# Two gated products, the normalisation, attention and routing between them: from four phases to one program

**Profile.** One profiled execution on the slowest core, in us unless ns is written; L12 is line 12 of the kernel. 1 busy time (PEld: TensorE's weight loads), 2 busy tenths in 40 slices (PEclk: granted clock), 3 DMA queues, 4 the chain that ended last, 5 costly groups with the idle time before them and its releaser, 6 DMA issues. The chain is left out here.

```text
span 2927.1 us, 42261 instructions
## 1 busy us (share of the span) xinstructions
PE 2590.2 (88%) x12424; PEld 2066.3 (71%) x12424; DVE 2060.9 (70%) x2576; ACT 1414.1 (48%) x2402; POOL 1596.2 (55%) x1268
## 2 busy tenths in 40 slices
PE   5479999999999999999999999999879999646998
PEld 5257777777777777777777777777668888545776
DVE  5468898988989888898888988889723222384323
ACT  3236666666666665666666666666622111112111
POOL 1148778787787877788787787877800000020000
PEclk9889999999999999999999999999989999757999
DMA  5455543334453346543335433434242221334221
GB/s 179 127 94 67 81 78 80 73 65 78 79 82 72 64 114 123 80 73 73 79 73 81 71 71 76 78 79 66 45 138 66 69 72 44 103 119 138 70 59 52
DMA packets 280128, 243.94 MB, mean 83 GB/s; under 512 B 24801, under 2 KB 215777, under 8 KB 279857
## 3 DMA queue, kind: packets, MB, share of 16 engines
q1 hardware_dynamic: 280048, 242.93, 37.9%
HBM read 201.06 MB, written 41.81 MB: 83 GB/s over the span
## 5 line engine op out<-in xcount | busy, mean ns | idle before, releaser
L653 POOL TENSOR_TENSOR m_q_acc<-m_q_acc,m_q_mask 128x576 f32<-128x576 f32 x448 | 684.2, 1527 | 322.6 <-ACT m_q_mask L906 275.9
L60 PE MATMUL m_p_in<-m_xn,m_wx 128*128 128x512 f32 x2304 | 565.0, 397 | 50.0 <-DVE m_cv L705 25.8
L60 PEld LDWEIGHTS m_p_in<-m_xn,m_wx 128*128 128x128 f32 x2304 | 428.0, 189 | 146.0 <-DVE m_cv L705 28.5
L705 DVE SCALAR_TENSOR_TENSOR m_cv<-m_p_in,m_cp,m_cv 128x511 f32<-128x511 f32 (+2 forms) x576 | 425.0, 742 | 47.0 <-ACT m_cv L868 33.4
L60 PE MATMUL m_p_ou<-m_ow,m_yt 128*128 128x512 f32 x1536 | 412.4, 420 | 11.4 <-DVE m_yt L733 6.1
L60 PE MATMUL m_p_gate<-m_wg,m_xn 128*128 128x512 f32 x1536 | 377.2, 394 | 5.8 <-ACT m_sg L880 5.8
L901 ACT ACTIVATE m_q_mask<-m_q_w 128x576 f32<-128x576 f32 x448 | 302.5, 675 | 137.7 <-POOL m_q_acc L653 74.9
L60 PEld LDWEIGHTS m_p_ou<-m_ow,m_yt 128*128 128x128 f32 x1536 | 296.6, 200 | 78.3 <-issue 7.4
L714 DVE TENSOR_TENSOR_SCAN m_dec<-m_dab,m_eye 128x1024 f32<-128x1024 f32 x128 | 338.9, 2648 | 0.0
L60 PEld LDWEIGHTS m_p_gate<-m_wg,m_xn 128*128 128x128 f32 x1536 | 285.8, 189 | 68.5 <-ACT m_sg L880 9.8
L906 ACT ACTIVATE m_q_mask<-m_q_mask 128x576 f32<-128x576 f32 x448 | 307.0, 685 | 14.2
(11 more groups left out here) (187 smaller groups left out, 4349.8 us busy)
## 6 DMA issues: line engine op xcount, KB each, us to landing
m_dab<-dat SPq DMA_DIRECT2D x128, 512.0 KB, 14.7
m_raw<-in_wx_dram SPq DMA_DIRECT2D x90, 256.0 KB, 5.2
m_raw<-in_ow_dram SPq DMA_DIRECT2D x64, 256.5 KB, 8.0
xnt<-n_xh SPq DMA_DIRECT2D x32, 512.0 KB, 2.9
m_raw<-in_wg_dram SPq DMA_DIRECT2D x62, 256.0 KB, 3.5
m_q_w<-in_w_dram SPq DMA_DIRECT2D x32, 288.0 KB, 6.4
dq<-m_q_res SPq DMA_DIRECT2D x32, 288.0 KB, 6.1
m_xn<-xnt SPq DMA_DIRECT2D x16, 512.0 KB, 10.4
```

The source lines that it names most:

```text
L60: last = pe.matmul(out, stat(a, k), mov(b, k), start=(n == 0), stop=(n == 3 * kt - 1))
L653: pool.tensor_tensor(q_acc[:], q_acc[:], q_mask[:, j % 2, :, :], ALU.subtract).then_inc(q_add, 1)
L705: dve.scalar_tensor_tensor(out=cv[:, b, j, d:SEQ], in0=p_in[j % 2][:, 0:SEQ - d], scalar=cp[:, j, 3 - d:4 - d], in1=cv[:, b, j, d:SEQ], op ...
```

**Old kernel.**

- median of 3 runs: 2926.01 us (2926.0 to 2929.1)
- profiled execution, its own time: 2928.92 us
- its span: 2927.1 us
- PE / PEld / DVE / ACT / POOL busy: 88% / 71% / 70% / 48% / 55%
- mean granted TensorE clock: 0.954 of full

**Computes.**

```
x  = L0_attn_hidden_states              # (4, 512, 512), so 2048 rows in 16 tiles of 128
xn = layernorm(x)
s  = mamba_like_scan(xn)                # the first 2/3 of the time, not touched
dq = nf4_quant_dequant(w1, w2, w3)      # 1376 x 512, 1376 x 512, 512 x 1376
x  = x + s * silu((silu(xn @ dq1.T) * (xn @ dq2.T)) @ dq3.T)
xn = layernorm(x)
q, k, v = xn @ Wq + bq, xn @ Wk + bk, xn @ Wv + bv        # q summed over 32 heads: 16 numbers a row
o  = softmax_e(q[d] * k[e] / 4) @ v     # per row, 16 x 16 scores
w  = top-2 of softmax(xn @ gate_w.T), scaled to sum 1     # 16 experts of 56 hidden units each
h  = silu(xn @ g.T) * (xn @ u.T) * w[expert]
x  = x + broadcast(o) * silu(h @ d.T)   # 896 hidden units
```

**Modification.**

`ffn_phase` and `attention_phase` go, and `norm_phase` is no longer called for the second normalisation. One function does all in 72 steps: 44 of the gated products and 28 of the experts. In the steps that follow a sequence's last down product, its four tiles are finished and normalised (one a step), then its scores and routing are computed in steps 6 to 9, between the products of the next sequence. Transposes and projections of the rows go through the one PSUM bank `pw`, where weights are transposed and routing weights spread as well. `h` and `ht` have one buffer in place of two, `gs` and `xo` are gone (SiLU writes `h`, the sum is written over `xi`). The expert weights are fetched, and split by ScalarE and GpSimd, in the last sequence of the first products, into the places of weights that have had their last use. Routing weights `wt` lie in what was gate weights.

```diff
@@ -1085,59 +1085,106 @@
-def ffn_phase(nc, S, tag, xnt_dram, hidden, weights, x_dram, s_dram, out_dram, turn, experts=None):
...
+def tail_phase(nc, S, xnt_dram, dq, x_dram, s_dram, x1_dram, xnt1_dram, head, o_dram, wt_dram, expert, out_dram):
+    NSEQ = T // SEQ
+    SEQS = 2 * NSEQ
+    GT = SEQ // P
+    widths = ([min(P, FF - f * P) for f in range(-(-FF // P))], [P] * MT)
+    NF = [len(w) for w in widths]
+    steps = [(s, f) for s in range(SEQS) for f in range(NF[s // NSEQ])]
+    begin = [steps.index((s, 0)) for s in range(SEQS)] + [len(steps)]
+    EXP0 = begin[NSEQ]
+    NORM, ROUTE = 2, 9
...
+        h = sb("h", [P, SEQ])
+        ht = sb("ht", [P, 2, SEQ], F32R)
+        xi, si = (sb(n, [P, 2, DM]) for n in ("xi", "si"))
+        ge = sb("ge", [P, GT, DM])
+        work = sb("work", [P, GT * QK * QK + 5 * GT * QK])
+        xh = sb("xh", [P, 2, DM], F32R)
...
+        x_hat = work[:, 0:DM]
+        sc = work[:, 0:GT * QK * QK].rearrange("p (a d e) -> p a d e", a=GT, d=QK)
+        wts = work[0:EXPERTS, 0:2 * SEQ].bitcast(F32R).rearrange("e (a b t) -> e a b t", a=GT, b=2)
+        mx, m2, one, eq, p2 = (work[:, (GT * QK + i * GT) * QK:(GT * QK + i * GT + GT) * QK].rearrange("p (a d) -> p a d", a=GT)
+                               for i in range(5))
+        wt = wg[0:EXPERTS, :, NF[1]:NF[1] + 2, :]
+        rep = wu[0:EXPERTS, 0, NF[1]:NF[1] + 2, :].rearrange("e a c -> e (a c)")[:, 0:MF]
+        wq = ge[:].rearrange("p a (d h) -> p a d h", d=QK)
...
+        def norm_tile(n):
+            for p in range(NSEQ):
+                c = n - begin[p + 1] - NORM
+                if 0 <= c < GT:
+                    return GT * p + c
+            return None
+        def stage(n, k):
+            for p in range(NSEQ):
+                if n - begin[p + 1] == k:
+                    return p
+            return None
+        def out_tile(n):
+            s, f = steps[n]
+            return GT * (s - 1) + f - 1 if s >= 1 and 1 <= f <= GT else None
...
+        def expert_pieces(n):
+            s, f = steps[n]
+            return range(3 * (f - 2), 3 * (f - 1)) if s == NSEQ - 1 and 2 <= f < 2 + NF[1] else ()
...
+            def load_wt(s):
+                p = s % NSEQ
+                sp.wait_ge(wt_st, 16 * (p + 1))
+                for c in range(GT):
+                    sp.dma_start(wt[:, s % 2, :, c * P:(c + 1) * P].bitcast(F32), wt_dram[GT * p + c]).then_inc(wt_ld[s % 2], 16)
+            def load_rows(t):
+                r, net = t % 2, t // NT
+                after(sp, stored[r], 16 * (t // 2))
+                after(sp, normed, min(t - 1, NT))
+                if net == 1 and t % GT == 0:
+                    sp.wait_ge(o_st, 16 * (t // GT - NSEQ + 1))
+                sp.dma_start(xi[:, r, :], (x_dram, x1_dram)[net][t % NT]).then_inc(in_ld[r], 16)
+                src = (s_dram, o_dram)[net][t % NT]
+                sp.dma_start(si[:, r, 0:src.shape[-1]], src).then_inc(in_ld[r], 16)
+            def store_rows(t):
+                sp.wait_ge(res_ok, t + 1)
+                sp.dma_start((x1_dram, out_dram)[t // NT][t % NT], xi[:, t % 2, :]).then_inc(stored[t % 2], 16)
...
+            sp.wait_ge(wsplit, 5)
+            for s in range(1, SEQS + 1):
+                t0 = GT * (s - 1)
+                if s + 1 < SEQS:
+                    sp.wait_ge(u_done, begin[s])
+                    load_xn(s + 1)
+                if s == NSEQ:
+                    sp.wait_ge(u_done, begin[s])
+                    load_wt(s)
+                if NSEQ <= s < SEQS - 1:
+                    after(sp, w_done, begin[s] - EXP0)
+                    load_wt(s + 1)
+                load_rows(t0)
+                load_rows(t0 + 1)
+                for c in range(GT):
+                    t = t0 + c
+                    if 1 <= c and c + 1 < GT:
+                        load_rows(t + 1)
+                    if s <= NSEQ and c >= 1:
+                        store_xh(t - 1)
+                    store_rows(t)
+                    if s == NSEQ + 1 and c == 0:
+                        store_o(NSEQ - 1)
+                    if s == NSEQ + 1 and c == 1:
+                        store_wt(NSEQ - 1)
+                if s <= NSEQ:
+                    store_xh(t0 + GT - 1)
+                if s < NSEQ:
+                    store_o(s - 1)
+                    store_wt(s - 1)
             for r in range(2):
...
+        @block.gpsimd
+        def _(pool):
+            def expert_load(n):
+                src, buf, _, _ = expert_views(n)
+                pool.dma_start(buf, src).then_inc(e_ld[n % 3], 16)
+            def expert_low(n):
+                _, buf, high, low = expert_views(n)
+                pool.wait_ge(e_hi, n + 1)
+                pool.tensor_tensor(low, buf, high.bitcast(F32), ALU.subtract).then_inc(e_lo, 1)
+                if n + 3 < E:
+                    pool.wait_ge(e_lo, n + 1)
+                    expert_load(n + 3)
+                if n == E - 1:
+                    pool.wait_ge(e_lo, E)
+                    pool.dma_start(rep_raw, S.rep_dram).then_inc(rep_ld, 16)
+            pool.memset(half[:], -0.5).then_inc(var_eps, 1)
+            pool.wait_ge(var_eps, 1)
+            pool.wait_ge(w_lo, W)
+            for n in range(3):
+                expert_load(n)
+            for n in range(len(steps)):
+                p = stage(n, 7)
+                if p is not None:
+                    pool.wait_ge(summed, p + 1)
+                    pool.tensor_tensor(sc, sc, along(vv), ALU.mult).then_inc(with_v, 1)
+                t = out_tile(n)
+                if t is not None and t < NT:
+                    pool.wait_ge(mean_var, t + 1)
+                    after(pool, normed, t)
+                    pool.tensor_scalar(ve[:], mv[:, 1:2], EPS, 1.0, ALU.add, ALU.mult).then_inc(var_eps, 1)
+                    pool.wait_ge(var_eps, t + 2)
+                    pool.tensor_tensor(rstd[:], ve[:], half[:], ALU.pow).then_inc(rstd_ok, 1)
+                for e in expert_pieces(n):
+                    expert_low(e)
...
+            def expert_high(n):
+                kind, f = e_order[n]
+                _, buf, dst, _ = expert_views(n)
+                last = begin[NSEQ - 1] + f
+                act.wait_ge(e_ld[n % 3], 16 * (n // 3 + 1))
+                act.wait_ge(d_done if kind == "d" else u_done, last + 1)
+                act.activation(dst, buf, ACT.Copy).then_inc(e_hi, 1)
...
+            for n, (s, f) in enumerate(steps):
+                w = widths[s // NSEQ][f]
+                if n >= 1:
+                    high(n - 1)
+                act.wait_ge(g_done, n + 1)
+                after(act, lo_ok, n)
+                act.activation(h[0:w, :], pg[n % 2][0:w, :], ACT.Silu).then_inc(silu_ok, 1)
+                t = norm_tile(n)
+                if t is not None:
+                    act.wait_ge(x_turned, t + 1)
+                    after(act, x_st, 16 * t)
+                    after(act, p_mm, t)
+                    after(act, wt_st, 16 * (t // GT))
+                    act.activation(xh[:, 0, :], pw[:], ACT.Copy).then_inc(x_hi, 1)
+                if s == 0:
+                    if f + 1 < NF[0]:
+                        high_weight("g", f + 1)
+                        high_weight("u", f + 1)
+                    high_weight("d", f)
+                p = stage(n, 7)
+                if p is not None:
+                    act.wait_ge(less_max, 2 * p + 1)
+                    act.activation(pr[:], pr[:], ACT.Exp).then_inc(expd, 1)
+                    act.wait_ge(less_max, 2 * p + 2)
+                    act.activation(sc, sc, ACT.Exp, scale=float(QK) ** -0.5).then_inc(expd, 1)
+                if f == 0 and s >= 1:
+                    silu_sums(s - 1)
+                for e in expert_pieces(n):
+                    expert_high(e)
+            high(len(steps) - 1)
+            silu_sums(SEQS - 1)
...
+            def row_stats(t):
+                dve.wait_ge(res_ok, t + 1)
+                dve.bn_stats(stat[:], xi[:, t % 2, :]).then_inc(stats, 1)
+                dve.wait_ge(stats, t + 1)
+                after(dve, rstd_ok, t)
+                dve.bn_aggr(mv[:], stat[:]).then_inc(mean_var, 1)
+            def normalise(t):
+                dve.wait_ge(rstd_ok, t + 1)
+                after(dve, x_turned, t)
+                after(dve, wt_st, 16 * (t // GT))
+                dve.tensor_scalar(x_hat, xi[:, t % 2, :], mv[:, 0:1], rstd[:], ALU.subtract, ALU.mult).then_inc(normed, 1)
+            def low_rows(t):
+                dve.wait_ge(x_hi, t + 1)
+                dve.tensor_tensor(xh[:, 1, :], pw[:], xh[:, 0, :].bitcast(F32), ALU.subtract).then_inc(x_lo, 1)
+            def projected(t):
+                dve.wait_ge(p_mm, t + 1)
+                dve.tensor_tensor(part[:], pw[:, 0:NQ], bias[:], ALU.add).then_inc(part_ok, 1)
+                dve.wait_ge(part_ok, t + 1)
+                dve.tensor_tensor(qkvr[:, t % GT, :], part[:], pw[:, NQ:2 * NQ], ALU.add).then_inc(proj_ok, 1)
...
+            for n, (s, f) in enumerate(steps):
```

(245 more changed lines are left out.)

384 lines of the change are left out of this document (134 added, 250 removed).

**Forecast.** The prediction took TensorE to bound both product stages: 138.5 us removed, less 38 us back and some 4 us for unseen waits, net -96 us, giving 2830 us, range 2806 to 2868.

**Effect.** The edit saved 3.2% of the run time.

| | before | after |
|---|---|---|
| median | 2927.56 us (2926.0 to 2932.98, 4 runs) | 2835.1 us (2830.74 to 2836.91, 4 runs) |
| ratio after to before, 95% interval | | 0.9678 (0.9666 to 0.9691) |
| span of the profiled execution | 2927.1 us | 2832.0 us |
| mean granted TensorE clock | 0.954 | 0.973 |

The account below looks back on a forecast made before the run.

Parts of the forecast that it names:

- slow restart: First group of twelve products after the gap: 4.87 us where later ones take 3.02; merging removes about 2 us.
- unseen waits: Allowance for small waits not seen in the profile: some 4 us back.
- The gap, 138.5 us: Between the two product stages: merging removes 136.5 us without products and about 2 us of restart at half clock.
- Row transposes and projections: On TensorE, four transposes and eight short products per tile between large ones: 1.15 us each, 18 us; 20 with routing transposes.
- Scores hide in VectorE's idle time: VectorE idles 5.5 us of an 8.2 us step; score operations of 1.75, 1.75 and 1.2 us, over three steps, hide.
- Splitting expert weights, 7 us: Where GpSimd splits expert weights and ScalarE waits for it: 7 us back.
- Routing weights, 4 us: Routing weights loaded only when the last gate/up products free their buffer, behind 2 MB of inputs: 4 us back.
- Head weights, 3 us: Cost for the head weights: 3 us back.
- the end, 4 us: At the kernel's end, rows are stored before their buffer is loaded again: 4 us back.
- The other side: ScalarE and VectorE, in program order with single buffers, could stall 72 steps 2 us or more: about 2975 us; slower 0.04.

Follow-up runs that it names:

- short low halves: The changed kernel, with GpSimd's subtraction for the low halves of expert weights covering 8 of 512 columns: 2824.03 us, ratio 0.9636 to the kernel before.

**Why the prediction was right.**

The forecast was 2830 us, 96 us less, by this sum: a gap of 138.5 us goes, 42 come back. Measured were 2835.1 us. The main cause is as forecast: TensorE no longer stands still for the second normalisation, attention and routing. Between the last down product of the first part and the first product of the experts 136.5 us passed before; with that work left out of the four phases 26.5 us stayed, so 110 were the work itself. In the merged program the same work costs TensorE 33 us (593.7 us without it, 626.7 with it, over the same stretch). The gain divides accordingly. Against the 2929.7 us that the kernel before took beside these runs, the change's ratio of 0.9678 is a gain of 94 us: 79 is work that is hidden (left out, it saves 114 us in the phases and 35 in the merged program), and 15.5 is what the boundary was worth (2815.5 us separate and 2800.0 merged, both without the middle).

The terms add up. From the first gate product of this part to the end of the span it took 782.0 us before and 689.3 after, 92.7 less. The gap of 136.5 us and some 2 us of slow restart behind it are gone, and the losses named below sum to 46 (25 for transposes and projections, 7.7, 5.9, 2.4, and 4.9 at the end). The forecast had 38 us of named losses and 4 us for "unseen waits" that no row stood behind: that allowance covered half of what the named terms were short of, and that it did is luck.

Step by step:

- **The gap, 138.5 us.** Right. At 2547.49 us the experts' first product follows the down product before it without a break. But a slow restart, 2 us of this term, has its like in the new kernel, behind the wait for the routing weights (see there).
- **Row transposes and projections, 18 us for 16 tiles, 20 with the routing transposes.** The mechanism was right, the size too small: 1.15 us a tile were forecast; measured were 9.61 us for a step with a tile less 8.16 for one without, 1.45 us a tile and 23 in all, and with the routing transposes (0.46 us, four times) 25. The parts are as forecast (0.36 us of transposes, 0.81 of projections); missing was that the large groups behind a change of shape take 2.87 and 2.85 us to the next start, in place of 2.72.
- **Scores hide in VectorE's idle time.** Right in three of four sequences: there TensorE waits for no result of VectorE in the score steps. In the fourth it does not hold, see next. The forecast's price, 1.75 us for each of the two 128x1024 operations, was a mean that hid the cause: before the change three of the four products for the scores took 1.21 or 1.22 us and one 3.37, while GpSimd multiplied by v.
- **Splitting expert weights, 7 us.** The place and about the size were right (two waits of 1.4 us, one of 2.3 with products of 4.57 us at a granted clock of 0.60 behind it, one of 0.5), but the cause given, that ScalarE waits for GpSimd, was only part of it. With GpSimd's subtractions cut to 8 of 512 columns all these waits went; with the loads left out and the subtractions whole, only the tile waits went, and two score waits of 1.7 and 1.9 us stayed. GpSimd's full operations hold VectorE's, a 128x64 operation of 0.22 us taking up to 1.6 beside a subtraction, and that makes the score steps late. In the tile steps it takes ScalarE's wait for a load; the stretch adds to it. Together 2 x 1.6 + 4.0 + 0.5 = 7.7 us.
- **Routing weights, 4 us.** Right in mechanism, too small: the wait was 2.9 us, but TensorE's clock fell behind it, and with the transfers of the routing weights issued ahead of those of the rows 5.9 us came back. A wait was priced, and not the half clock that follows.
- **Head weights, 3 us; the end, 4 us.** Near: from the first sequence's first gate product to the second's 108.2 us passed after and 105.8 before, 2.4 more, with one more wait of 1.6 us for a split weight in it; that the head weights cause it was not isolated. At the end it is 3.0 us (14.6 us from the last product to the end of the span, 11.5 before) for storing before reloading the same buffer, and another 1.9 that was not forecast (the last two groups of down products took 7.6 us in place of 5.7), since with one `ht` the last down products wait until the ones before have read it (1.62 us of wait).
- **The other side, 2 us of stall in each of 72 steps.** It did not come: a single `h` and `ht` cost nothing in the steps between, as TensorE has 5.4 us of gate and up products between the down product that frees `ht` and the one that needs it again. The buffer was felt only where no product stood between, at the very end.

On the VectorE operations held by GpSimd: the Trainium skill (SBUF — State Buffer, section "SBUF: two separate sides") states that a VectorE operation in a two-port mode, or with two SBUF inputs against a GpSimd operation that reads SBUF, and the GpSimd operation exclude each other for a whole instruction. The trace agrees: the product with v ran on GpSimd from 2518.60 for 2.40 us, and a 128x64 VectorE operation begun at 2518.88 took 2.20 and ended with it, while a single-input reduction beside GpSimd's next subtraction (2521.11) kept 0.22.

**What to carry to other kernels.**

Work that fills a gap of the bounding engine is worth hiding between its products even if it costs that engine something: here 110 us exposed became 33 hidden. Price each inserted group with the change of shape around it, and each wait of TensorE with the clock that may fall behind it. When GpSimd is given bulk work beside VectorE's short two-input operations, count each such operation as long as GpSimd's own; and issue the transfer that gates the next step ahead of bulk loads that nobody waits for yet.

**What the runs showed of the hardware that was not expected.**

- A single short wait can halve TensorE's clock, but its length alone does not decide. In this part of the program the next twelve products took 4.57, 5.46 and 4.60 us, where 2.9 is full clock, after waits of 2.28, 2.94 and 3.34 us (the last with the short low halves; granted clock 0.60, 0.50 and 0.66), and kept full clock after waits of 1.41, 1.70 and 1.92 us. In the 15 us before each of the first three TensorE had run at full clock with no wait. But in the part that the diff does not touch, the same trace of the change has two waits of 1.98 us, with the same groups of products before and behind them, of which one was followed by full clock (3.06 us, granted 1.00) and the other not (4.60 us, granted 0.60), and a wait of 2.71 us that was followed by full clock:

```profile
930.02 0.63 PE L1005 MATMUL m_p_turn<-m_eye,m_cv 128*128 128x128 f32 x4 [1.98 <-issue]
...
931.18 3.06 PE L60 MATMUL m_p_ou<-m_ow,m_yt 128*128 128x512 f32 x12 [0.21 <-DVE m_ow L775]
...
1913.19 0.63 PE L1005 MATMUL m_p_turn<-m_eye,m_cv 128*128 128x128 f32 x4 [1.98 <-issue]
...
1914.36 4.60 PE L60 MATMUL m_p_ou<-m_ow,m_yt 128*128 128x512 f32 x12 [0.21 <-DVE m_ow L775]
...
2104.20 0.63 PE L1005 MATMUL m_p_turn<-m_eye,m_cv 128*128 128x128 f32 x4 [2.71 <-issue]
...
2104.92 3.04 PE L60 MATMUL m_p_ou<-m_ow,m_yt 128*128 128x512 f32 x12
```

- Normalising 128x512 elements on VectorE, an operation with one tensor input, is held by GpSimd too: 0.54 us alone, 1.1 to 1.5 beside its subtractions. VectorE's products that read one input from PSUM kept their 0.69 us throughout.
- The kernel before already showed GpSimd holding VectorE, behind a mean of 1.75 us for the product for the scores (128x1024). One by one, the four took 1.22, 1.22, 3.37 and 1.21 us; the long one ran beside GpSimd's products with v, and in the merged program with short low halves the operation took 1.22 too. Two lines of the timeline before:

```profile
2605.36 6.71 POOL L1504 TENSOR_TENSOR a_sv<-a_sc,qkvr 128x1024 f32<-128x1024 f32 x2 [13.12 <-ACT a_sc L1512]
...
2606.51 3.37 DVE L1440 TENSOR_TENSOR a_sc<-qkvr 128x1024 f32<-128x1024 f32 x1
```
